# A three-layer compressed interaction network: the norms of three layers in one step per tile, and a fourth PSUM bank for VectorE

**Profiler page.** The page is one execution under the profiler, slowest core; times in us unless marked ns, Lnnn a source line. Parts: engine busy times, 40 slices in busy tenths (PEclk is TensorE's granted clock), DMA queues, the critical chain, the costliest instruction groups (busy, mean ns, idle before and its releaser), DMA issues. The chain is left out here.

```text
span 2029.2 us, 35234 instructions
## 1 busy us (share of the span) xinstructions
PE 1982.9 (98%) x8576; PEld 1559.3 (77%) x8576; DVE 1728.0 (85%) x6001; ACT 1558.3 (77%) x5388; POOL 1722.6 (85%) x1441
## 2 busy tenths in 40 slices
PE   3999999999999999999999999999999999999997
PEld 2777777777777777777777777777777777777776
DVE  4888888888888889888888888898888888888887
ACT  3777777777777777777777777787777777777886
POOL 1989888888888898888988888888889988888876
PEclk8999999999999999999999999999999999999999
DMA  7101111101111001111011111011110111110100
GB/s 193 38 15 28 40 40 38 36 7 40 40 40 38 21 23 40 40 40 36 5 40 40 40 37 27 17 40 39 40 38 8 36 39 40 38 31 12 40 2 2
DMA packets 52289, 71.13 MB, mean 35 GB/s; under 512 B 16354, under 2 KB 22099, under 8 KB 52083
## 3 DMA queue, kind: packets, MB, share of 16 engines
q1 hardware_dynamic: 52082, 68.89, 14.3%
HBM read 67.30 MB, written 1.57 MB: 34 GB/s over the span
## 5 line engine op out<-in xcount | busy, mean ns | idle before, releaser
L337 ACT ACTIVATE products<-inner,xrow 128x128 f32<-128x128 f32 x4992 | 1419.0, 373 | 402.3 <-PE inner L614 380.2
L493 DVE SCALAR_TENSOR_TENSOR part<-inner,xrow,part 128x128 f32<-128x128 f32 x4608 | 1311.1, 345 | 203.8 <-PE inner L614 193.1
L612 PE MATMUL inner<-wh,ph 128*128 128x512 f32 (+1 forms) x2560 | 1100.1, 430 | 8.4 <-DVE pl L424 3.9
L245 POOL TENSOR_TENSOR wide<-wide,products 128x512 f32<-128x512 f32 (+1 forms) x768 | 946.3, 1247 | 100.4 <-ACT products L337 92.8
L613 PE MATMUL inner<-wl,ph 128*128 128x512 f32 (+1 forms) x2560 | 990.5, 387 | 0.0
L614 PE MATMUL inner<-wh,pl 128*128 128x512 f32 (+1 forms) x2560 | 989.5, 387 | 0.0
L612 PEld LDWEIGHTS inner<-wh,ph 128*128 128x128 f32 x2560 | 481.7, 188 | 161.1 <-DVE part L493 59.4
L613 PEld LDWEIGHTS inner<-wl,ph 128*128 128x128 f32 x2560 | 482.7, 189 | 127.9 <-issue 52.2
L614 PEld LDWEIGHTS inner<-wh,pl 128*128 128x128 f32 x2560 | 481.2, 188 | 93.6
L245 POOL TENSOR_TENSOR wide<-products 128x512 f32<-128x512 f32 x256 | 327.6, 1296 | 145.7 <-ACT products L337 143.3
L232 POOL TENSOR_TENSOR x<-x,xa 117x512 f32<-117x512 f32 (+1 forms) x220 | 283.1, 1306 | 41.6 <-DMA x<-x 41.6
(11 more groups left out here) (33 smaller groups left out, 549.1 us busy)
## 6 DMA issues: line engine op xcount, KB each, us to landing
x<-x SPq DMA_DIRECT2D x64, 546.0 KB
x<-x SPq DMA_DIRECT2D x32, 468.0 KB
xa<-x SPq DMA_DIRECT2D x32, 234.0 KB
ws<-w SPq DMA_DIRECT2D x8, 512.0 KB, 15.2
xrow<-xr SPq DMA_DIRECT2D x32, 78.0 KB, 1.9
out<-outb SPq DMA_DIRECT2D x96, 16.0 KB, 1.4
ws<-w SPq DMA_DIRECT2D x2, 448.0 KB, 14.8
w0s<-w0a SPq DMA_DIRECT2D x1, 351.0 KB
```

The lines of the kernel that those rows point to most:

```text
L245: nc.gpsimd.tensor_tensor(sum_, before, products[:, (pair * GROUPS + g) % PRODUCT_SLOTS, cols], ALU.add).then_inc(adds, 1)
L337: ins = nc.scalar.activation(products[:, num % PRODUCT_SLOTS, cols], inner[POOL][num % ACT_SLOTS][:, cols], ACT.Copy, scale=xrow[i % 2][:, ...
L493: ins = nc.vector.scalar_tensor_tensor(to, source, scalar, sum_, ALU.mult, ALU.add)
L612: nc.tensor.matmul(to, ph[k][:, rows], high, start=True, stop=False)
```

**Timings so far.**

| | before |
|---|---|
| time, median of 3 runs | 2029.74 us (2028.98 to 2031.09) |
| profiled execution, its own time | 2030.97 us |
| its span | 2029.2 us |
| granted TensorE clock, mean | 0.996 |
| TensorE matmul (PE) busy | 1982.9 us (98%), 8576 instructions |
| VectorE (DVE) busy | 1728.0 us (85%), 6001 |
| ScalarE (ACT) busy | 1558.3 us (77%), 5388 |
| GpSimd (POOL) busy | 1722.6 us (85%), 1441 |

**Reference program.**

```python
def _cin_forward(x, ws, bs):          # x: 1024 x 39 x 16
    b, m, D = x.shape
    prev = x
    logit = []
    for k in range(len(ws)):          # 3 layers of 128 units
        h = prev.shape[1]
        z = jnp.einsum('bmd,bhd->bdmh', x, prev).reshape(b, D, m * h)
        t = jnp.einsum('bdc,co->bdo', z, ws[k]) + bs[k]
        t = jnp.transpose(t, (0, 2, 1))
        norm = jnp.sqrt(jnp.sum(t * t, axis=(-2, -1), keepdims=True))
        t = t / norm
        logit.append(t)
        prev = t
    return jnp.sum(jnp.concatenate(logit, axis=1), axis=-1)
```

**Modification.** The sums of squares, the sums over features, the roots, the chains and the reciprocals of the three layers get a layer dimension. Step e of the norms takes layer 0 of tile e, layer 1 of tile e-1 and layer 2 of tile e-2 together: one matmul with 96 columns, one root and one chain per tile where there were three. The norms no longer have a bank of their own but use the first columns of `acc12`, the bank into which the transposes write; the freed bank becomes a fourth one for VectorE. The transposes of pairs 2 and 3 of a tile are made together at turn 7 of the next tile, and the totals have two slots each. The outputs of layers 1 and 2 are one GpSimd operation per tile, and the store of layer 2 is issued behind the load of x and the store of layer 0. Several positions in the static order move.

```diff
--- before.py
+++ after.py
@@ -18,7 +18,7 @@
 GROUPS = -(-FIELDS // GROUP)
 WIDTH = [min(GROUP, FIELDS - GROUP * g) for g in range(GROUPS)]
 assert GROUP == 4
-DVE_SLOTS, ACT_SLOTS = 3, 2
+DVE_SLOTS, ACT_SLOTS = 4, 2
 PAIRS = 4
 TURNS = PAIRS * GROUPS
 MACS = PAIRS * FIELDS
@@ -27,23 +27,22 @@
 Z0_FIRST = 4
 
 
-TURN_AT = 5
-LAYER0_AT = [4, 6, 8, 16, 17, 21, 24]
-FEATURES_AT = {2: 10, 0: 28, 1: 32}
-SQUARE2_AT, LAYER1_AT, SQUARE0_AT, SQUARE1_AT, HIGH0_AT = 7, {15: 0, 26: 1}, 25, 28, 32
-ROOT_AT = {2: 11, 0: 29, 1: 33}
+TURN1_AT, TURN2_AT = {15: 0, 25: 1}, 7
+LAYER0_AT = [5, 7, 9, 12, 17, 18, 21]
+FEATURES_AT, ROOT_AT = 31, 32
+SQUARE2_AT, LAYER1_AT, SQUARE0_AT, SQUARE1_AT, HIGH0_AT = 10, {15: 0, 26: 1}, 23, 27, 35
 ROUND2_AT = [2, 4, 6, 8, 10]
-Z0_AT = {0: (0, 1, 2), 10: (3, 4), 15: (5,), 18: (6,)}
-OUTPUT_AT = {2: 14, 1: 38}
+Z0_AT = {0: (0, 1, 2), 5: (3,), 10: (4, 5), 15: (6,)}
+OUTPUT_AT = 38
 
 
 PARTS_AT, MERGE_AT = 1, 12
-SCALE_AT = 20
+SCALE_AT = 33
 LOW1_AT = {62: 0, 104: 1}
-SUM_AT = {2: 30, 0: 106, 1: 115}
-CHAIN_AT = {2: 44, 0: 117, 1: 134}
-COLUMNS_AT = {2: 35, 0: 139, 1: 111}
-DIVIDE_AT, LOW0_AT = 121, 138
+SUM_AT = {2: 46, 0: 94, 1: 108}
+COLUMNS_AT = {2: 54, 0: 143, 1: 114}
+CHAIN_AT = 122
+DIVIDE_AT, LOW0_AT = 128, 141
 LOW2_AT = [14, 22, 28, 38, 66]
 CHAIN = 4
 
@@ -74,7 +73,7 @@
         part = sb("part", [128, 2, 2, UNITS])
         wide = sb("wide", [128, 2, ROWS])
         merged = sb("merged", [128, 2, ROWS])
-        total = [sb(f"total{e}", [128, UNITS]) for e in (DVE, POOL)]
+        total = [sb(f"total{e}", [128, 2, UNITS]) for e in (DVE, POOL)]
         identity = sb("identity", [128, 128])
         xa = sb("xa", [128, ROWS])
         x0 = sb("x0", [128, K0, ROWS])
@@ -85,18 +84,18 @@
         wl = sb("wl", [128, 2, FIELDS, UNITS], f32r)
         bias = sb("bias", [128, 3])
         ones = sb("ones", [128, 128])
-        ssq = sb("ssq", [128, TB])
-        usum = [None, sb("usum1", [128, TB]), sb("usum2", [128, TB])]
-        rroot = sb("rroot", [128, TB])
-        half = sb("half", [128, TB])
-        refined = sb("refined", [128, TB])
-        rinv = [sb(f"rinv{k}", [128, TB]) for k in range(3)]
+        ssq = sb("ssq", [128, 3, TB])
+        usum = sb("usum", [128, 3, TB])
+        rroot = sb("rroot", [128, 3, TB])
+        half = sb("half", [128, 3, TB])
+        refined = sb("refined", [128, 3, TB])
+        rinv = sb("rinv", [128, 3, TB])
         outb = sb("outb", [128, 3, TB])
         inner = [[bank(f"inner{e}_{n}") for n in range((DVE_SLOTS, ACT_SLOTS)[e])] for e in (DVE, POOL)]
         acc0 = bank("acc0")
         acc12 = bank("acc12")
-        norms = bank("norms", (128, 2 * TB))
-        nrm, root = norms[:, 0:TB], norms[:, TB:2 * TB]
+        nrm = acc12[:, 0:3 * TB].rearrange("p (k b) -> p k b", k=3)
+        root = acc12[:, 3 * TB:6 * TB].rearrange("p (k b) -> p k b", k=3)
 
         PARTS = [(n * FIELDS // len(ROUND2_AT), (n + 1) * FIELDS // len(ROUND2_AT)) for n in range(len(ROUND2_AT))]
         PART_OF = [n for n, (a, b) in enumerate(PARTS) for _ in range(a, b)]
@@ -142,15 +141,24 @@
             if value > 0:
                 eng.wait_ge(s, value)
 
-        def norm_no(layer, i):
-
-            if layer == 0:
-                return 0 if i == 0 else i * 3 - 2
-            return i * 3 + layer + 1 - (i == TILES - 1)
-
-        def out12_no(layer, i):
-
-            return 2 * i + layer
+        def norms_of(e):
+
+
+            i = e - 1
+            return [k for k, j in ((0, i + 1), (1, i), (2, i - 1)) if 0 <= j < TILES]
+
+        def square_no(layer, i):
+
+            if layer == 0 and i == 0:
+                return 0
+            e = i + (1, 1, 2)[layer] - (layer == 0)
+            before = sum(len(norms_of(n)) for n in range(e))
+            order = [k for k in (2, 0, 1) if k in norms_of(e)]
+            return before + order.index(layer)
+
+        def span(e):
+            ks = norms_of(e)
+            return slice(ks[0], ks[-1] + 1)
 
         X0_DMAS = (1 + PER_K) * 16
 
@@ -177,7 +185,7 @@
                 if layer == 0:
                     sp.wait_ge(out0_ready, i + 1)
                 else:
-                    sp.wait_ge(out12_ready, out12_no(layer, i))
+                    sp.wait_ge(out12_ready, i + layer)
                 sp.dma_start(bass.AP(out.tensor, (i + layer * TILES) * (128 * TB), [[TB, 128], [1, TB]]),
                              outb[:, layer, :]).then_inc(out_stored[layer], 16)
 
@@ -213,13 +221,13 @@
                     sp.wait_ge(macs, i * MACS)
                     sp.wait_ge(products_ready, i * TURNS)
                     load_xrow(i + 1)
-                if i > 0:
-                    store(2, i - 1)
                 if i + 2 < TILES:
                     sp.wait_ge(acc0_ready, i + 2)
                     load_x0(i + 2)
                 if i + 1 < TILES:
                     store(0, i + 1)
+                if i > 0:
+                    store(2, i - 1)
                 store(1, i)
             store(2, TILES - 1)
             for k in range(3):
@@ -257,12 +265,17 @@
                                         by_fields(wide[:, 1, :]), ALU.add
                                         ).then_inc(merged_ready, 1)
 
-            def output(layer, i):
-                pool.wait_ge(chain, (norm_no(layer, i) + 1) * CHAIN)
-                pool.wait_ge(summed[layer], i + 1)
-                wait(pool, out_stored[layer], i * 16)
-                nc.gpsimd.tensor_tensor(outb[:, layer, :], usum[layer][:], rinv[layer][:], ALU.mult
-                                        ).then_inc(out12_ready, 1)
+            def output(i):
+
+                pool.wait_ge(chain, (i + 2) * CHAIN)
+                ks = slice(1 if i < TILES else 2, 3 if i > 0 else 2)
+                if i < TILES:
+                    pool.wait_ge(summed[1], i + 1)
+                    wait(pool, out_stored[1], i * 16)
+                if i > 0:
+                    pool.wait_ge(summed[2], i)
+                    wait(pool, out_stored[2], (i - 1) * 16)
+                nc.gpsimd.tensor_tensor(outb[:, ks, :], usum[:, ks, :], rinv[:, ks, :], ALU.mult).then_inc(out12_ready, 1)
 
             nc.gpsimd.memset(ones[:], 1.0).then_inc(ones_set, 1)
             pool.wait_ge(x0_loaded, X0_DMAS)
@@ -276,27 +289,25 @@
                             pool.wait_ge(x0_loaded, (i + 2) * X0_DMAS)
                             for j in Z0_AT[n]:
                                 product0(j, z0_ready)
-                        if n == OUTPUT_AT[2] and i > 0:
-                            output(2, i - 1)
-                        if n == OUTPUT_AT[1]:
-                            output(1, i)
+                        if n == OUTPUT_AT:
+                            output(i)
                         if g >= 2:
                             add_group(i, v, g)
                     merge(i, v)
-            output(2, TILES - 1)
+            output(TILES)
 
         @block.scalar
         def _(act):
             def square0(i):
                 act.wait_ge(acc0_ready, i + 1)
-                wait(act, ssq_ready, norm_no(0, i))
+                wait(act, ssq_ready, square_no(0, i))
                 nc.scalar.activation(sq[:], acc0[:], ACT.Square, bias=bias[:, 0:1]).then_inc(sq_ready, 1)
 
             def layer1(i, h):
                 cols = slice(h * PAIR, (h + 1) * PAIR)
                 act.wait_ge(turned, i * PAIRS + h + 1)
                 wait(act, summed[1], i)
-                wait(act, sq_ready, norm_no(1, i - 1) + 1 if i > 0 else 0)
+                wait(act, sq_ready, square_no(1, i - 1) + 1 if i > 0 else 0)
                 nc.scalar.activation(u1[:, cols], acc12[:, cols], ACT.Identity, bias=bias[:, 1:2]).then_inc(u1_ready, 1)
                 wait(act, pl_ready[1], i * 2 + h - 1)
                 nc.scalar.activation(ph[1][:, cols], acc12[:, cols], ACT.Identity, bias=bias[:, 1:2]
@@ -304,7 +315,7 @@
 
             def square1(i):
                 act.wait_ge(u1_ready, i * 2 + 2)
-                wait(act, ssq_ready, norm_no(1, i))
+                wait(act, ssq_ready, square_no(1, i))
                 nc.scalar.activation(sq[:], u1[:], ACT.Square).then_inc(sq_ready, 1)
 
             def square2(i):
@@ -316,7 +327,8 @@
             def square_root(e):
                 act.wait_ge(nrm_ready, e + 1)
                 wait(act, chain, e * CHAIN)
-                nc.scalar.activation(root, nrm, ACT.Sqrt, scale=0.25).then_inc(root_ready, 1)
+                nc.scalar.activation(root[:, span(e), :], nrm[:, span(e), :], ACT.Sqrt, scale=0.25
+                                     ).then_inc(root_ready, 1)
 
             def high0(i):
                 act.wait_ge(prev0_ready, i + 1)
@@ -357,24 +369,20 @@
                     if i > 0:
                         if n == SQUARE2_AT:
                             square2(i - 1)
-                        if n == ROOT_AT[2]:
-                            square_root(norm_no(2, i - 1))
                     if i + 1 < TILES:
                         if n == SQUARE0_AT:
```

(112 more changed lines are left out.)

**Estimate beforehand.** TensorE, busy for 98% of the span, was taken to bound the kernel. Savings of 0.36 + 0.07 + 0.45 = 0.88 us per tile, some 27 us in 31 tiles, gave 2003 us, range 1994 to 2020.

**Effect.** Faster: a run takes 0.75% less time than it did.

| | before | after |
|---|---|---|
| time, median | 2029.97 us (4 runs) | 2014.53 us (4 runs, 2014.29 to 2015.47) |
| ratio | | 0.9925, 95% interval 0.9912 to 0.9939 |
| span of the profiled execution | 2029.2 us | 2013.7 us |
| first matmul of turn 0 of tile 0 | 38.84 us | 37.79 us |
| first matmul of tile 1 | 106.36 us | 102.61 us |

The kernel is faster by 15.4 us (0.75%). In the two traces 11.8 us of it lie between the first matmul of tile 1 and the first of the last turn (0.37 to 0.38 us per tile), 2.7 us in tile 0 and 1 us ahead of tile 0. The start of tile 0 was between 37.2 and 39.8 us in all the traces of this study, so that last microsecond lies within the scatter of the starts.

The account below looks back on a forecast made before the run.

Parts of the forecast that it names:

- fewer sums over features: TensorE, each tile: three sums at 0.23 us become one of 96 columns at 0.33 us, saving 0.36 us.
- joined transposes: TensorE, each tile: two groups of transposes become one, estimated at 0.05 to 0.1 us, counted as 0.07 us.
- the fourth bank: VectorE's banks, late turns of each tile: nearly all waits of TensorE for them go, saving 0.45 us per tile.
- the old loss at turn 38: Turn 38: VectorE, delayed by layer 1's chain, still holds its third bank, costing TensorE 0.35 us.
- the bank at the pair's end: Pair's end, where add_parts frees the bank: a smaller wait of about 0.14 us, expected to go nearly wholly.
- strongest counter case: Turns 31 and 32: chain precedes ScalarE's root, VectorE waits about 1.5 us, banks run out, about 2050 us; slower given 0.06.
- The new order of the stores: Stores of the outputs: their new order frees nothing that anyone waits for, so no gain was counted.

Follow-up runs that it names:

- the late chain: Changed kernel with the chain begun at VectorE's multiply-add 126 instead of 122 and the divide at 132 instead of 128: 2002.55 us, ratio 0.9865 to the kernel before.

**Why the kernel gained 15.4 us and not the 27 us forecast.**

The forecast was 2003 us with a range of 1994 to 2020, and 0.88 us saved per tile: 0.36 by fewer sums over features on TensorE, 0.07 by joined transposes, 0.45 by the fourth bank. The time was 2014.53 us, with 0.37 us saved per tile. The main cause of the outcome is the fourth bank: with three banks and all else as changed the kernel took 2047.82 us, so the bank is worth 33.3 us, and the rest of the change costs 17.9 us, because it makes VectorE wait 0.9 us per tile for the square root.

That the time fell into the range owes something to luck. The forecast had the old losses too small and the sums over features too dear, and this partly made up for new losses of 0.82 us per tile that it had put at nothing.

What bounds the kernel, TensorE, was said rightly. The matmuls of its turns start 0.23 us apart (0.17 with 384 columns) but for the pieces put in and the losses named here, and the difference of the two traces is found in its starts: 11.8 us from tile 1 on, 2.7 us in tile 0 and 1 us ahead of it, which is scatter.

The sum over features was priced a little too high. The forecast gave a sum of 96 columns 0.33 us, by the slope between matmuls of 32 and of 512 columns. It costs 0.23 us by the one timed closely and 0.26 us on the mean, as a sum of 32 columns does (0.24 us), so going from three to one saves 0.45 us per tile. Both widths have the same two weight loads, 0.42 us together, which points to the loads setting the price; no run tried a sum without them. The Trainium skill, page "TensorE: Matmul & The Clock Gate", section "Back-to-back issue gap", says that in a stream the spacing of matmuls is set by the load and the matmul together. These rows agree: with the same loads, 64 further columns left the distance between the matmuls on both sides at 0.69 us.

The joined transposes gave about 0.06 us per tile: turns 7 and 8, with four transposes and one layer 0 matmul, take 4.05 us, against 3.61 us with the layer 0 matmul alone, so four cost 0.45 us where two pairs apart cost 0.51.

The bank was the step that failed. The forecast read old losses of 0.49 us per tile for VectorE's banks and counted 0.45 us of them as gain. Over all turns they were 0.65 us (0.25 in turn 37, 0.13 in 38, 0.19 in 31 and 32, the rest in crumbs), and they are gone: the turns 37 and 38 together fell from 3.10 to 2.78 us, and turn 32, which had lost time to the bank at the pair's end, lost none. But the forecast put nothing in their place, and the trace after has 0.58 us lost at turns 39 and 0, 0.18 in turn 17 and 0.06 in turn 37, 0.82 us in all. The account (sums, transposes, old losses, new losses) is -0.45 - 0.06 - 0.65 + 0.82 = -0.34 us per tile, against -0.37 measured; 0.03 us stay unassigned.

The forecast also laid the old loss at turn 38 to the chain of layer 1 alone. That turn needs the bank of turn 35, which VectorE gives back with the first multiply-add of the last row here, before the change:

```profile
1029.60 0.69 DVE L424 TENSOR_TENSOR pl<-acc,ph 128x512 fp32r<-128x512 f32 x1
...
1030.45 0.69 DVE L437 TENSOR_REDUCE outb<-acc 128x32 f32<-128x512 f32 x1
1031.05 3.20 DVE L493 SCALAR_TENSOR_TENSOR part<-inner,xrow,part 128x128 f32<-128x128 f32 x12
```

Behind the chain (four operations, 1.1 us) stood the low part and the column sum of layer 0, 1.4 us, on the same engine. Both stay near the tile's end in the new order, now ahead of the bank of turn 36. With three banks and the chain behind the root, turn 39 waits for that bank, and turn 38 takes 1.77 us instead of 1.36; how much of this each piece of work costs was not tried.

The main cause of what is missing is the wait of VectorE for the root. The new order puts the chain behind VectorE's multiply-add 122, in turn 31, but ScalarE does the root only behind its multiplies of turn 31, so VectorE idles 0.9 us in each tile. It has no idle time from there to the end of the tile, so it hands back every bank later. Moving the chain and the divide four multiply-adds on took this wait away and brought 12.0 us (2002.55 us). Moving the divide alone by the same four multiply-adds left the wait and cost 15.9 us (2030.38 us), because the delay then reached ScalarE, which has two banks; those two kernels differ by the chain's place alone, and by 27.8 us. The forecast named this wait as its strongest counter case, with 1.5 us of waiting and 2050 us; the wait was 0.9 us, and the fourth bank took up part of it: with three banks the kernel does take 2047.82 us. The Trainium skill, same page, section "Architectural detail: the array is 16× 32×32, not 1× 128×128", says that ScalarE and VectorE work through their queues strictly in order. The trace agrees: VectorE had two multiply-adds of the bank of turn 31 left to do, and they waited behind the reciprocal.

The second cause is that layer 0's matmuls behind turns 16 and 17 moved to 17 and 18. ScalarE does layer 1's two activations at turn 15 and had been given the time for them by the matmul at turn 16; putting one back there brought 4.4 us alone and 4.9 us on top of the late chain (1997.69 us). The forecast didn't look at ScalarE's banks at all.

So the gain has two parts of opposite sign. Without the fourth bank the rest of the change makes the kernel 17.9 us slower (2047.82 us), although it takes 0.5 us of TensorE's work from each tile, 15.5 us in 31 tiles. The fourth bank gives 33.3 us, and nearly half of that goes into hiding a wait that the same change brought in: with the chain four multiply-adds later the bank is worth 17.1 us and the rest of the change is no loss but a gain of 10.3 us (2019.68 us with three banks).

Tile 0, which the forecast left as it was, gained 2.7 us (67.5 to 64.8 us from its first matmul to that of tile 1). With three banks it took 66.3 us, so about half of this is the fourth bank. VectorE also splits the weights of layer 2 in this tile, and the bank may help there; this wasn't tried.

The new order of the stores was not tried alone. No engine waited for a transfer after the first 110 us in either trace, so nothing points to it.

**What to carry to other kernels.**

When several small chains are gathered into one, look for the slowest of the engines that feed its first step: a consumer placed one turn before its producer waits in every tile, and the wait is paid where the banks run out: here three turns later with three banks, where it cost all of its 0.9 us, and eight turns later with four, where it cost about half. A further buffer is a budget for delays; before counting it as a gain, ask what the same change spends it on, and look at the engine with the fewest buffers. Work that lengthens a turn for the bounding engine can be what lets another engine catch up, so moving it by one turn isn't free.

**What the runs showed of the hardware that was not expected.**

The time of a reciprocal on VectorE grows steeply with its width. The groups by shape before and then after (mean ns behind the busy time):

```profile
L403 DVE RECIPROCAL rroot<-norms 128x32 f32<-128x32 f32 x96 | 33.9, 353 | 1.1 <-ACT norms L319 1.1
...
L409 DVE TENSOR_TENSOR refined<-norms,half 128x32 f32<-128x32 f32 x96 | 18.2, 189 | 0.1
```

```profile
L411 DVE RECIPROCAL rroot<-acc 128x96 f32<-128x96 f32 x30 | 22.7, 758 | 27.0 <-ACT acc L330 27.0
...
L418 DVE TENSOR_TENSOR refined<-acc,half 128x96 f32<-128x96 f32 x30 | 7.4, 247 | 0.0
```

64 further columns cost the addition 58 ns (0.9 ns each) and the reciprocal 405 ns (6.3 ns each). So three chains of 353 + 188 + 189 + 352 ns, 3.25 us per tile, became one of 758 + 248 + 247 + 742 ns, 2.00 us, and the reciprocals are three quarters of it: gathering saves the fixed part of each operation only. And a sum over features with float32 weights costs TensorE about 0.25 us whether it has 32 or 96 columns (0.24 and 0.26 us on the mean).
